# Moving the first eigenvalue count onto GpSimd, keeping the pivots of the last count, and fetching inputs earlier

## The diff under test

- The coarse count is taken out of the second block. GpSimd makes it inside the first: at each reflection it advances the leading minors of the shifted matrix (three-term recurrence, 16 shifts wide, four operations) by one row, and every eight rows it measures their size and scales two of them. The diagonal is brought to it in batches of four columns over TensorE and ScalarE. VectorE then counts from products of neighbouring minors.
- The recurrence at the midpoint is left out. The pivots of the last fine count are kept in `q`, and the shift that each partition has chosen is picked from it. The twist is always between rows 63 and 64; the scans are 64 wide, and there are three solves instead of two.
- `D` and `nE2` come from the first block; the power for the degrees stands ahead of the masks on GpSimd.
- The constants, the first two groups of `x` and the first `xin` are fetched during the first block; the first `xw` are asked for at the end of the second block. Semaphores are no longer cleared between the blocks.

```diff
-SOLVES = 2
+SOLVES = 3
 LOW, HIGH = -0.1251, 2.1253
+WIDE = (HIGH - LOW) / (N * SHIFTS + 1)
+RESIZE = 8
+BATCH = 4
...
             sp.dma_start(A[:], adj_dram).then_inc(adj_in, 16)
+            for begin in fetch:
+                begin(sp)
...
+            pool.wait_ge(deg_base, 1)
+            nc.gpsimd.tensor_tensor(col(DI), col(DEG), col(EXPONENT), ALU.pow).then_inc(deg_root, 1)
...
+            g = t
+            g.step(nc.gpsimd.iota(grid[:], [[1, SHIFTS]], base=1, channel_multiplier=SHIFTS,
+                                  allow_small_or_imprecise_dtypes=True))
+            g.step(nc.gpsimd.tensor_scalar(grid[:], grid[:], WIDE, LOW, ALU.mult, ALU.add))
+            g.done(nc.gpsimd.memset(half_power[:], -0.5))
+            g.step(nc.gpsimd.memset(polynomials[:, 0, :], 1.0))
+            c = t
+            def take_diagonal(b):
+                columns = slice(b * BATCH, (b + 1) * BATCH)
+                pool.wait_ge(matrix_ready, (b + 1) * BATCH)
+                if b > 1:
+                    pool.wait_ge(diag_kept, b - 1)
+                nc.gpsimd.tensor_tensor(diagonal[b % 2][:], M[:, columns], ident[:, columns], ALU.mult).then_inc(diag_masked, 1)
+            def square_edges(b):
+                columns = slice(b * BATCH, (b + 1) * BATCH)
+                pool.wait_ge(edges_ready, min((b + 1) * BATCH, REFLECTIONS))
+                c.step(nc.gpsimd.tensor_tensor(nE2[:, columns], E[:, columns], E[:, columns], ALU.mult))
+                c.step(nc.gpsimd.tensor_scalar(nE2[:, columns], nE2[:, columns], 1.0e-30, -1.0, ALU.max, ALU.mult))
+            def next_polynomial(m):
+                new, now, old = (polynomials[:, i, :] for i in (m + 1, m, max(m - 1, 0)))
+                pool.wait_ge(diag_kept, m // BATCH + 1)
+                if m == 0:
+                    c.step(nc.gpsimd.tensor_tensor(new, grid[:], D[:, 0:1].to_broadcast([N, SHIFTS]), ALU.subtract))
+                    return
+                part = c.done(nc.gpsimd.tensor_tensor(weighted[:], grid[:], D[:, m:m + 1].to_broadcast([N, SHIFTS]), ALU.subtract))
+                c.done(nc.gpsimd.tensor_tensor(new, old, nE2[:, m - 1:m].to_broadcast([N, SHIFTS]), ALU.mult))
+                c.until(part)
+                c.step(nc.gpsimd.tensor_tensor(weighted[:], weighted[:], now, ALU.mult))
+                last = nc.gpsimd.tensor_tensor(new, new, weighted[:], ALU.add)
+                if m == N - 1:
+                    last.then_inc(coarse_ready, 1)
+                    return
+                c.step(last)
+            def keep_size(m):
+                new, now = (polynomials[:, i, :] for i in (m + 1, m))
+                middle = slice(SHIFTS // 2, SHIFTS // 2 + 1)
+                if m % RESIZE == 4:
+                    c.step(nc.gpsimd.tensor_scalar(reach[:, 0:1], now[:, middle], now[:, middle], 1.0e-37, ALU.mult, ALU.add))
+                    c.step(nc.gpsimd.tensor_scalar(reach[:, 1:2], new[:, middle], new[:, middle], reach[:, 0:1],
+                                                   ALU.mult, ALU.add))
+                if m % RESIZE == 5:
+                    c.step(nc.gpsimd.tensor_tensor(reach[:, 0:1], reach[:, 1:2], half_power[:], ALU.pow))
+                if m % RESIZE == 0 and m > 0:
+                    smaller = reach[:, 0:1].to_broadcast([N, SHIFTS])
+                    c.done(nc.gpsimd.tensor_tensor(now, now, smaller, ALU.mult))
+                    c.step(nc.gpsimd.tensor_tensor(new, new, smaller, ALU.mult))
             def reflect(k, remaining, parity):
                 now = k + 1
                 pool.wait_ge(tail_ready, now)
                 nc.gpsimd.tensor_tensor(open_tail[:], tail, below[:, now:now + 1], ALU.mult).then_inc(open_tail_ready, 1)
+                if k > BATCH:
+                    next_polynomial(k - BATCH - 1)
                 pool.wait_ge(inverses_ready, now)
-                pool.sem_inc(inverses_seen, 1)
                 nc.gpsimd.tensor_tensor(open_gain[:], inverses[:, 1:2], below[:, now:now + 1],
                                         ALU.mult).then_inc(open_gain_ready, 1)
+                if now % BATCH == 0:
+                    take_diagonal(k // BATCH)
+                elif k > 0 and k % BATCH == 0:
+                    square_edges(k // BATCH - 1)
+                if k > BATCH:
+                    keep_size(k - BATCH - 1)
             every_reflection(reflect)
+            take_diagonal(N // BATCH - 1)
+            square_edges(N // BATCH - 1)
+            for m in range(REFLECTIONS - BATCH - 1, N):
+                next_polynomial(m)
+                if m < N - 1:
+                    keep_size(m)
...
+            def spread_diagonal(b):
+                pe.wait_ge(diag_masked, b + 1)
+                pe.matmul(diagP[:, 0:BATCH], ones[:], diagonal[b % 2][:], start=True, stop=True).then_inc(diag_ready, 1)
...
+                if k > 0 and k % BATCH == 0:
+                    spread_diagonal(k // BATCH - 1)
...
+            def keep_diagonal(b):
+                act.wait_ge(diag_ready, b + 1)
+                nc.scalar.activation(D[:, b * BATCH:(b + 1) * BATCH], diagP[:, 0:BATCH], ACT.Copy).then_inc(diag_kept, 1)
...
+                if k > 0 and k % BATCH == 0:
+                    keep_diagonal(k // BATCH - 1)
...
+            v.wait_ge(diag_kept, N // BATCH)
+            v.wait_ge(coarse_ready, 1)
+            t.step(V.scalar_tensor_tensor(E[:, 1:REFLECTIONS], signs[:, 0:REFLECTIONS - 1], 1.0, E[:, 1:REFLECTIONS],
                                           ALU.subtract, ALU.mult))
-            V.tensor_tensor(scrap[:], M[:], ident, ALU.mult).then_inc(diag_ready, 1)
-            v.wait_ge(diag_row_ready, 1)
-            t.step(V.tensor_copy(D[:], tailP[:, 0:N]))
...
-            load(sp)
             transfer(sp)
+            first_inputs(sp)
...
-            v.wait_ge(tables, 12)
-            t.step(V.tensor_tensor(nE2[:], E[:], E[:], ALU.mult))
-            t.step(V.tensor_scalar(nE2[:], nE2[:], 1.0e-30, -1.0, ALU.max, ALU.mult))
+            v.wait_ge(tables, 8)
...
-            wide = (HIGH - LOW) / (N * SHIFTS + 1)
-            t.step(V.tensor_scalar(shift[:], spread[:], wide, LOW, ALU.mult, ALU.add))
-            count_below()
+            t.step(V.tensor_tensor(q[:], polynomials[:, 1:N + 1, :], polynomials[:, 0:N, :], ALU.mult))
+            t.step(V.tensor_scalar(negative[:], q[:], 0.0, None, ALU.is_gt))
+            t.step(V.reduce_sum(count[:], negative[:].rearrange("p i s -> p s i"), AX_X))
...
-            t.step(V.scalar_tensor_tensor(col(MID), col(H), 0.5 * (SHIFTS + 1), col(LO), ALU.mult, ALU.add))
-            t.step(V.tensor_scalar(a[:], D[:], col(MID), None, ALU.subtract))
-            down.done(V.tensor_copy(Dd[:, 0:1], a[:, 0:1]))
-            up.done(V.tensor_copy(Du[:, N - 1:N], a[:, N - 1:N]))
-            down.wait()
-            for i in range(1, N):
-                j = N - 1 - i
-                down.done(V.reciprocal(Rd[:, i - 1:i], Dd[:, i - 1:i]))
-                up.wait()
-                up.done(V.reciprocal(Ru[:, j + 1:j + 2], Du[:, j + 1:j + 2]))
-                down.wait()
-                down.done(V.scalar_tensor_tensor(Dd[:, i:i + 1], Rd[:, i - 1:i], nE2[:, i - 1:i], a[:, i:i + 1], ALU.mult, ALU.add))
-                up.wait()
-                up.done(V.scalar_tensor_tensor(Du[:, j:j + 1], Ru[:, j + 1:j + 2], nE2[:, j:j + 1], a[:, j:j + 1], ALU.mult, ALU.add))
-                down.wait()
-            up.wait()
-            t.done(V.tensor_scalar(Rd[:, 0:N - 1], Rd[:, 0:N - 1], 1.0e12, None, ALU.min))
-            t.done(V.tensor_scalar(Ru[:, 1:N], Ru[:, 1:N], 1.0e12, None, ALU.min))
-            t.step(V.tensor_tensor(gam[:], Dd[:], Du[:], ALU.add))
...
-            t.step(V.tensor_tensor(Y[:], Y[:], hit[:], ALU.subtract))
+            t.step(V.tensor_scalar(col(PICK), col(C), 1.0, None, ALU.max))
+            t.step(V.tensor_scalar(shift[:], frac[:], col(PICK), -1.0e38, ALU.not_equal, ALU.mult))
+            t.step(V.tensor_tensor(q[:], q[:], shift[:, None, :].to_broadcast([N, N, SHIFTS]), ALU.add))
+            t.step(V.reduce_max(gam[:], q[:], AX_X))
+            t.step(V.reciprocal(R[:], gam[:]))
+            t.done(V.tensor_scalar(R[:], R[:], 1.0e12, None, ALU.min))
+            t.step(V.tensor_scalar(col(SPACING), col(H), float(SHIFTS + 1), None, ALU.mult))
+            t.done(V.scalar_tensor_tensor(G[:, half:N], R[:, half:N], -1.0, E[:, half - 1:N - 1], ALU.mult, ALU.mult))
+            t.done(V.scalar_tensor_tensor(F[:, 1:half], R[:, 0:half - 1], -1.0, E[:, 0:half - 1], ALU.mult, ALU.mult))
+            t.step(V.tensor_scalar(scale[:], R[:], col(SPACING), None, ALU.mult))
+            def outwards(start):
+                t.done(V.tensor_tensor_scan(Y[:, half:N], G[:, half:N], start[:, half:N], start[:, half - 1:half],
+                                            ALU.mult, ALU.add))
+                t.step(V.tensor_tensor_scan(reversed_columns(Y[:, 0:half], half), reversed_columns(F[:, 1:half + 1], half),
```

(140 more changed lines are left out.)

40 lines of the change are left out of this document (9 added, 31 removed).

## The program it belongs to

```python
deg = jnp.sum(A, axis=0) + jnp.sum(A, axis=1) - jnp.diagonal(A)
d_inv_sqrt = jnp.where(deg > 0, jax.lax.rsqrt(deg), 0.0)
L_norm = d_inv_sqrt[:, None] * (jnp.diag(deg) - A) * d_inv_sqrt[None, :]
_, U = jnp.linalg.eigh(L_norm)
agg = jnp.einsum('mn,bnd->bmd', U.T, features)
h = jax.nn.relu(agg @ W1 + b1) @ W2 + b2
out = jnp.einsum('nm,bmd->bnd', U, h)
```

## Where the time went without the edit

| | us |
|---|---|
| time, median of 3 | 1429.48 (1427.61 to 1433.07) |
| profiled execution: its own time / span of its trace | 1426.69 / 1425.0 |
| VectorE busy | 1084.6 (76%) |
| TensorE busy, matmuls | 1057.1 (74%) |
| ScalarE busy | 803.1 (56%) |
| GpSimd busy | 172.3 (12%) |

### Its profile

How to read it: one execution, slowest core, us unless ns; L and a number is a source line. 1 busy time by engine, 2 the same in 40 slices (tenths; PEclk the granted TensorE clock), 3 DMA queues, 4 the chain that set the end, 5 groups by cost and what they waited for, 6 DMA issues and landing times.

```text
span 1425.0 us, 23869 instructions
## 1 busy us (share of the span) xinstructions
PE 1057.1 (74%) x6161; PEld 867.2 (61%) x6161; DVE 1084.6 (76%) x5394; ACT 803.1 (56%) x2921; POOL 172.3 (12%) x466
## 2 busy tenths in 40 slices
PE   5777777777674720049988789988799888899875
PEld 4666666666553520036976667976568866679754
DVE  6888888888799999944576864577855768745777
ACT  3555555555431310016777857778667778667786
POOL 2111111111120000000111020111111110201111
PEclk9999999999995555569999899999999989999997
DMA  0000000000031410031000030000120000100001
GB/s 3 1 1 1 2 1 1 1 1 1 1 94 44 134 44 0 1 87 32 1 1 2 1 91 1 1 1 2 32 60 1 2 1 2 30 1 1 1 1 31
DMA packets 45237, 25.44 MB, mean 18 GB/s; under 512 B 1921, under 2 KB 44066, under 8 KB 45090
## 3 DMA queue, kind: packets, MB, share of 16 engines
q1 hardware_dynamic: 45090, 23.81, 6.0%
HBM read 15.42 MB, written 8.39 MB: 17 GB/s over the span
## 4 chain that ended last, share of the span: by engine, by line
PE 32%; DVE 12%; ACT 8%; issue 3%; POOL 1%; DMA 0%; DVEq 0%; POOLq 0%; ACTq 0%; SPq 0%
PE P L1116 11%; PE P L1064 6%; PE P L1124 6%; PE P L1069 2%; ACT x L1218 2%; ACT S L1286 2%; DVE stats L1325 2%; DVE S L1397 1%; PE P L1178 1%; DVE top L1402 1%; DVE t L1415 1%; PE P L1133 1%; PE P L1162 1%; POOL t L1052 1%; ACT t L1266 1%
## 5 line engine op out<-in xcount | busy, mean ns | idle before, releaser
L194 PE MATMUL productP<-M,ident_tail 128*128 128x127 f32 (+63 forms) x254 | 87.4, 441 | 71.1 <-DVE M L314 71.1
L1116 PE MATMUL P<-t,WihT 128*128 128x128 f32 (+1 forms) x832 | 119.4, 290 | 9.7 <-POOL t L1052 9.7
L1124 PE MATMUL P<-step_h,WhhT 128*128 128x128 f32 (+2 forms) x768 | 123.4, 304 | 0.0
L194 PEld LDWEIGHTS productP<-M,ident_tail 128*128 128x128 f32 x254 | 63.7, 312 | 94.9 <-DVE M L314 94.9
L1238 ACT ACTIVATE gate_i<-P,half_bias 128x128 f32<-128x128 f32 (+3 forms) x160 | 69.1, 432 | 88.0 <-PE P L1124 65.3
L1116 PEld LDWEIGHTS P<-t,WihT 128*128 128x128 f32 x832 | 109.9, 191 | 13.2 <-POOL t L1052 12.5
L1045 POOL TENSOR_TENSOR rstd<-variance,minus_half 128x4 f32<-128x4 f32 x64 | 64.5, 1007 | 434.8 <-DVE variance L1335 434.8
L1124 PEld LDWEIGHTS P<-step_h,WhhT 128*128 128x128 f32 x768 | 108.9, 191 | 4.4 <-DVE step_h L1368 0.6
L1355 DVE SCALAR_TENSOR_TENSOR gate_i<-gate_i,gate_g 128x128 f32<-128x128 f32 (+2 forms) x96 | 38.3, 399 | 84.5 <-ACT gate_g L1238 84.5
L191 PE MATMUL tailP<-ident_tail 128*128 128x128 f32 (+63 forms) x254 | 87.7, 443 | 19.7 <-DVE ident_tail L298 8.5
L1286 ACT ACTIVATE S<-S,ntop 128x128 f32<-128x128 f32 x256 | 98.6, 390 | 0.0
(11 more groups left out here) (341 smaller groups left out, 3033.5 us busy)
## 6 DMA issues: line engine op xcount, KB each, us to landing
x_here<-x SPq DMA_DIRECT2D x16, 256.0 KB, 3.0
feature_products<-made SPq DMA_DIRECT2D x16, 256.0 KB, 2.4
xin<-x SPq DMA_DIRECT2D x16, 256.0 KB, 2.9
xw<-feature_products SPq DMA_DIRECT2D x16, 256.0 KB, 3.3
out<-y SPq DMA_DIRECT2D x16, 256.0 KB, 2.3
W<-L_gnn_W SPq DMA_DIRECT2D x3, 64.0 KB
Wqkv<-L_gnn_W SPq DMA_DIRECT2D x1, 192.0 KB
Wg<-L_gnn_Wg SPq DMA_DIRECT2D x2, 64.0 KB
```

The costliest lines, as they stand in the source:

```text
L194: pe.matmul(productP[:, remaining], tails, M[:, remaining], start=True, stop=True).then_inc(product_ready, 1)
L1116: last = pe.matmul(place, c["WihT"][:, p - 1, gate * H:(gate + 1) * H], sources(s, p, t), start=bank not in fresh, stop=not t, skip_group_ ...
L1124: last = pe.matmul(gate_place(s, p, t, gate), c["WhhT"][:, p - 1, gate * H:(gate + 1) * H], step_h[s][:, 0:G * windows(p)], start=False, s ...
```

## Forecast, written ahead of the run

The prediction took both blocks ahead of the layers as one serial chain each, with VectorE's chain setting the end. Its terms, -38 -60 -5 -5 -2.5 +5 +3, were written as -102 us, giving 1327 us, range 1312 to 1352.

## Measured

Run time went down by 5.6%.

The changed kernel takes 1349.31 us (median of 4 runs, 1347.95 to 1349.85) against 1429.2 us: the ratio is 0.9436, 95% interval 0.9416 to 0.9456, about 80 us less. One correction to the description above: before, the first block ended at 389.3 us in the trace, not at 377 us.

A forecast was written before the change was run, and what follows sets the result against it.

The forecast's parts named there:

- the largest term: VectorE, from the midpoint subtraction to the norm of the vectors: 72 us replaced by an estimated 12 us, 60 us gone.
- The terms of the forecast for that stretch: Ahead of the first fine count: -38 coarse count, -2.5 start, -5 first passage, +5 end, +3 extra multiply and delays.
- The fine counts give 45.5 us as the price of a coarse count, 7 us stay, 38 us go: Second block, VectorE: coarse count costs about a fine count's 45.5 us; product, comparison and reduction stay; 38 us gone.
- the opening one: Both blocks ahead of the layers: one serial chain each, so what leaves VectorE's chain leaves the end.
- From the midpoint to the norm 72 us shrink to 12 us: VectorE: wide addition, wide maximum, reciprocal and half-width scans for three solves replace the 72 us; 60 us gone.
- TensorE's products of `x`, which were to end before the vectors: Product stage on TensorE: shifts ahead too and should end before the vectors; no size of its own.
- Four more GpSimd operations fit into each reflection: First block: four dependent 16-wide operations take about 1.1 us and fit GpSimd's 1.77 us idle before the open gain.
- the forecast's strongest way to slower: GpSimd's chain takes over 2.6 us, delaying the open gain 0.85 us in 122 reflections: 1440 us; slower given 0.03.
- The 3 us set down for TensorE's extra multiply and small delays: First block: TensorE's extra multiply at every fourth reflection and small delays cost perhaps 3 us more.
- The end of the first block adds 5 us: GpSimd's last four minors, after the last diagonal, do not fit beside the reflections and add 5 us.
- The start gives 2.5 us, the two passages 5 us each: Power no longer waits behind GpSimd's masks: 2.5 us; earlier transfer, nothing cleared: 5 us before layers, 5 between first blocks.
- The layers stay as they are: The layers, behind the two blocks: unchanged, no term in the sum.

## Afterwards

### Why the prediction was mostly right

The forecast was 1327 us, with a range of 1312 to 1352 us; 1349.3 us was measured, inside the range but near its slow end. (Its terms add up to 102.5 us, written as 102.) The direction and the largest term were right, the gain was put 22 us too high, and one step is the cause. **The main cause of the outcome:** the kept pivots shorten VectorE's serial chain by 59 us (with this part alone the kernel before went from 1427.3 to 1367.3 us), and 15 us more were gained ahead of the first fine count, from the coarse count, the start and the first passage between blocks. The terms of the forecast for that stretch add up to 37.5 us. It would have given about 40 us had TensorE not held back the sum of the coarse count for 24.75 us: with the matmul for that sum moved forward on TensorE the changed kernel took 24.8 us less. Ahead of the layers 6.7 us were gained, and the layers took 3.3 us more.

1. *The fine counts give 45.5 us as the price of a coarse count, 7 us stay, 38 us go.* As work on VectorE this held: from its first operation in the second block to the complete counts it took 13.7 us, where before it took 52.5 us. As a gain in time it did not. The step that failed is the opening one, that both blocks ahead of the layers are one serial chain each, so that what leaves VectorE's chain leaves the end. The second block has a second chain on TensorE and ScalarE, the matrices that build the basis and the turning of the weights, 39 us from 393.2 to 432.2 us, and the 128x1 matmul that VectorE needs next stood behind it in TensorE's program. With that matmul moved into the middle of the basis chain the kernel took 1324.6 us, 25 us less. That lies 2 us from the forecast, partly by luck, since the small misses named under 3 to 6 cancel each other. The same kind of move in the kernel before gave nothing (ratio 1.0003): the count was the later of the two there.

2. *From the midpoint to the norm 72 us shrink to 12 us.* They shrank to 13.3 us. The wide addition took 2.29 us, the wide maximum 2.29 us, the 128x128 reciprocal 0.95 us. TensorE's products of `x`, which were to end before the vectors, did: it stood idle for 46 us before the vectors' first matmul.

3. *Four more GpSimd operations fit into each reflection.* They did: the 127 reflections took 371.8 us before and after. The four took 0.94 us (1.1 us forecast), and GpSimd's idle time ahead of the open gain, the product that each reflection takes from GpSimd, fell from 1.77 to 0.86 us. Three more dependent operations in each, 0.9 us, cost 0.05 us a reflection; six more, 1.8 us, cost 0.82 us and ended at 1457.5 us, slower than before. So the forecast's strongest way to slower, a GpSimd chain of over 2.6 us that ends at 1440 us, was a real one. The 3 us set down for TensorE's extra multiply and small delays did not appear.

4. *The end of the first block adds 5 us.* From the last reflection to the end of the block it was 8.3 us instead of 1.7 us, 6.6 us more. GpSimd still had six minors to make there and not four (1.9 us for the two), and the last scale factor was computed though nothing uses it (1.4 us). With GpSimd's minors left out altogether the kernel took 7.4 us less even though TensorE's order still held the sum: TensorE started its chain at 386.5 us instead of 393.2 us.

5. *The start gives 2.5 us, the two passages 5 us each.* The start gave 3.35 us. Between the first two blocks VectorE's and TensorE's common pause went from 3.5 to 0.5 us; ahead of the layers 6.7 us were gained. With the first inputs fetched by the layers again the kernel took 3.2 us more, so about half of that was the transfer. The rest, some 3 us, is left for the clearing of semaphores; no run took that alone.

6. *The layers stay as they are.* They took 804.0 us instead of 800.7 us, with the same code. The early fetch is not the cause: without it they took 803.2 us. In all 13 traces, all with these layers, they took 799.0 to 804.5 us, the shortest in one of the fastest changed kernels. Seven hundred us after its first product TensorE was as far in the changed kernel as before (4263 and 4257 matmuls by the traces), so the difference arises in the last 100 us. There the granted TensorE clock averaged 0.86 of full speed before and 0.83 in the changed kernel, and this splits all 13 traces: those with 0.82 or 0.83 took 802.3 to 804.5 us, those with 0.86 to 0.90 took 799.0 to 800.9 us. What decides between these levels, and whether the clock is the cause or goes with it, stays open.

### What to carry to other kernels

When one engine's chain is shortened, look at every place where it asks another engine for something small, and read what stands ahead of that request in the other engine's program: an order that cost nothing can become the limit the moment the request comes earlier. Idle time of a helper engine is a budget with a sharp edge, to be measured between its two deadlines and not over the span: here GpSimd idled 0.86 us ahead of the open gain, 0.9 us more work in each reflection cost 0.05 us and 1.8 us more cost 0.82 us. And a serial tail that a helper engine is given is only hidden while the others have work: here it showed as 8.3 us behind the last reflection. Start its first links before the last input arrives.

### What the hardware showed unexpectedly

A small GpSimd operation with two inputs beside a wide VectorE operation with two inputs from SBUF took as long as the latter: 2.23 us instead of 0.20 us for 128x4, against 2.23 us for 128x1984. A GpSimd operation on one tensor beside VectorE's wide comparison took 1.03 us instead of 0.23 us. VectorE lost nothing in this place, where it had begun both operations first; at the start of the second block, where GpSimd's 128x128 products began 0.07 us ahead of it, its 128x2048 product took 2.53 us, and 2.29 us for the addition of the same size with GpSimd idle. The Trainium skill states this in "SBUF — State Buffer", section "Who interferes with whom": VectorE and GpSimd share a pair of ports, held for a whole instruction by the one that starts first, and a VectorE instruction with two SBUF inputs contends with a GpSimd instruction that reads SBUF. The trace agrees for the product, which VectorE began 0.06 us ahead of GpSimd: the two ended within 0.06 us of each other. For the comparison the same section says that a one-input operation of this kind can take both ports as well; the 1.03 us agree with that, as VectorE had begun 0.27 us before and ended 0.08 us before GpSimd's operation, and no run separated it.

During the reflections of the changed kernel, where VectorE's operations last 0.15 to 0.35 us, no such loss could be seen on either side: a 16-wide GpSimd operation took 0.22 us there as in the quiet end, and the reflections took 371.8 us as before. With three more GpSimd operations in each reflection a loss does show: the small VectorE operations ahead of the one that uses the open gain took 0.036 us longer together in each reflection, and one of them 0.226 us on average instead of 0.210 us.
